# Two mixture-of-experts layers: expert and tile numbers loaded one by one, fewer waits, another order of products, other last groups

## The diff under test

Numbers of experts and tiles are loaded singly, each ahead of the products (or the transfer, or the addition) that use it. In both layers TensorE makes the hidden products ahead of the turn, and ScalarE activates ahead of its copy. Several waits that other waits contain are left out. In the second layer the eight tiles 48 to 55 become two groups of four, and the normalization of a group begins four units after its last unit rather than five.

```diff
 def route(nc, c, ex, shared):
...
+        def expert_of(engine, s):
             return nc.values_load_multi_w_load_instructions(
-                ex.table[0:1, s:s + LOADED], [engine], min_val=0, max_val=ex.n - 1,
+                ex.table[0:1, s:s + 1], [engine], min_val=0, max_val=ex.n - 1,
...
             def turn(s):
                 pe.wait_ge(taken[s % TAKEN], 16 * (s // TAKEN + 1))
-                wait_past(pe, rows_ready, s - TURNS + 1)
+                if 0 < s < 3:
+                    pe.wait_ge(rows_ready, s)
...
-            def output(s, e):
+            def output(s):
+                e = expert_of(mybir.EngineType.PE, s)
...
             for s in range(STEPS):
-                if s % LOADED == 0:
-                    experts = experts_of(mybir.EngineType.PE, s)
+                if s + 2 < STEPS:
+                    hidden(s + 2)
                 if s + 3 < STEPS:
                     turn(s + 3)
-                if s + 2 < STEPS:
-                    hidden(s + 2)
-                output(s, experts[s % LOADED])
+                output(s)
...
             def rows_transposed(s):
                 act.wait_ge(turned, s + 1)
-                if s >= DEEP:
-                    act.wait_ge(hid_made, s - DEEP + 1)
...
             def activate(s):
                 u = s % 2
                 act.wait_ge(hid_made, s + 1)
-                if s >= DEEP:
-                    act.wait_ge(y_made, s - DEEP + 1)
...
             for s in range(STEPS):
+                if s + 2 < STEPS:
+                    activate(s + 2)
                 if s + 3 < STEPS:
                     rows_transposed(s + 3)
-                if s + 2 < STEPS:
-                    activate(s + 2)
...
 def route_pairs(nc, c, ex, pairs, out):
-    S, RING, DEEP, AHEAD, LOAD = UNITS, 12, 4, 2, UNITS_LOADED
-    PORTION, KEEP_AFTER = 8, 5
-    ends = list(range(8, NT - 8 + 1, 8)) + [NT - 4, NT - 2, NT]
+    S, RING, DEEP, AHEAD = UNITS, 12, 4, 2
+    PORTION, KEEP_AFTER = 8, 4
+    ends = list(range(8, NT - 16 + 1, 8)) + [NT - 12, NT - 8, NT - 4, NT - 2, NT]
...
-            def hidden(u, tile):
-                pe.wait_ge(rows_ready, needed(u) + 1)
-                wait_past(pe, hid_ready, u - 2)
+            def hidden(u):
+                tile = tile_of(mybir.EngineType.PE, u)
+                if u == 0 or needed(u) > needed(u - 1):
+                    pe.wait_ge(rows_ready, needed(u) + 1)
...
-            def output(u, expert):
+            def output(u):
+                expert = expert_of(mybir.EngineType.PE, u)
...
             for u in range(S):
+                if u + AHEAD < S:
+                    hidden(u + AHEAD)
                 if u % 2 == 0 and u // 2 + 3 < NT:
                     turn(u // 2 + 3)
-                if u + AHEAD < S:
-                    if (u + AHEAD) % LOAD == 0:
-                        tiles = tiles_of(mybir.EngineType.PE, u + AHEAD)
-                    hidden(u + AHEAD, tiles[(u + AHEAD) % LOAD])
-                output(u, experts[u % LOAD])
+                output(u)
...
             def activate(u):
                 act.wait_ge(hid_made, u + 1)
-                wait_past(act, y_made, u - DEEP + 1)
...
             for u in range(S - AHEAD):
+                activate(u + AHEAD)
                 if u % 2 == 0 and u // 2 + 3 < NT:
                     rows_transposed(u // 2 + 3)
-                activate(u + AHEAD)
...
-            def add_output(u, tile):
+            def add_output(u):
+                tile = tile_of(mybir.EngineType.DVE, u)
```

More of the change, by code:

```diff
@@ L763 @@
 GRP = 4
-GROUPS, TAKEN, LOADED = 2, 8, 4
+GROUPS, TAKEN = 2, 8
 SCORED, EARLY = 6, 20
@@ L773 @@
 FETCHED, HELD = 16, 8
-UNITS_LOADED = 8
 def edges_of_walk():
@@ L835, in prepare_choice @@
         self.group_steps = (TOPK * TOK // GROUPS + self.n * (P - 1)) // P
-        self.table_len = -(-GROUPS * self.group_steps // LOADED) * LOADED
         self.slots, self.gates = choice.slots, choice.gates
@@ L841, in prepare_choice @@
         self.token_no, self.high, self.low = (sb(x, [P, NT * TOPK]) for x in ("token_no", "high", "low"))
-        self.table = sb("table", [1, self.table_len], I32)
+        self.table = sb("table", [1, GROUPS * self.group_steps], I32)
 class Pairs:
@@ L851, in __init__ @@
         self.take = sb("take", [P, NT], I32)
-        padded = -(-UNITS // UNITS_LOADED) * UNITS_LOADED
-        self.experts, self.tiles = sb("experts", [1, padded], I32), sb("tiles", [1, padded], I32)
+        self.experts, self.tiles = sb("experts", [1, UNITS], I32), sb("tiles", [1, UNITS], I32)
         self.until, self.unit_no = sb("until", [P, NEDGE]), sb("unit_no", [P, UNITS])
@@ L1373, in _ @@
             nc.vector.tensor_copy(ex.taken[:, 0, :], token_bank[:, 0:S])
-            nc.vector.memset(ex.table[:, GROUPS * ex.group_steps:], 0)
-            nc.vector.tensor_copy(ex.table[:, 0:GROUPS * ex.group_steps], expert[:, :, :].rearrange("p g s -> p (g s)"))
+            nc.vector.tensor_copy(ex.table[:, :], expert[:, :, :].rearrange("p g s -> p (g s)"))
 def route(nc, c, ex, shared):
@@ L1408, in route @@
         block = ctx.enter_context(nc.Block())
-        def experts_of(engine, s):
+        def expert_of(engine, s):
             return nc.values_load_multi_w_load_instructions(
-                ex.table[0:1, s:s + LOADED], [engine], min_val=0, max_val=ex.n - 1,
-                skip_runtime_bounds_check_because="the choice counts the experts passed and takes the minimum with the last one")[1]
+                ex.table[0:1, s:s + 1], [engine], min_val=0, max_val=ex.n - 1,
+                skip_runtime_bounds_check_because="the choice counts the experts passed and takes the minimum with the last one")[1][0]
         @block.gpsimd
@@ L1429, in _ @@
             for s in range(STEPS):
-                if s % LOADED == 0:
-                    experts = experts_of(mybir.EngineType.SP, s)
+                expert = expert_of(mybir.EngineType.SP, s)
                 if s >= RING:
                     sp.wait_ge(hid_made, s - RING + 1)
-                sp.dma_start(w1_now[s % RING][:, :], flat(ex.w1[:, bass.ds(experts[s % LOADED], 1), :])).then_inc(w1_in[s % RING], 16)
+                sp.dma_start(w1_now[s % RING][:, :], flat(ex.w1[:, bass.ds(expert, 1), :])).then_inc(w1_in[s % RING], 16)
             for r in range(RING):
@@ L1825, in _ @@
             nc.vector.tensor_scalar(at_place[:, :], place_no[:, :], tile_no[:, 0:1], None, ALU.is_equal).then_inc(vector_did, 1)
-            nc.vector.memset(pairs.tiles[:, UNITS:], 0)
-            nc.vector.memset(pairs.experts[:, UNITS:], 0)
-            nc.vector.tensor_copy(pairs.tiles[:, 0:UNITS], tile_of[0:1, :])
+            nc.vector.tensor_copy(pairs.tiles[:, :], tile_of[0:1, :])
             dve.wait_ge(inverted, PARTS)
@@ L1835, in _ @@
             dve.wait_ge(tabled, 1)
-            nc.vector.tensor_copy(pairs.experts[:, 0:UNITS], table_bank[0:1, UNITS:2 * UNITS])
+            nc.vector.tensor_copy(pairs.experts[:, :], table_bank[0:1, UNITS:2 * UNITS])
 def route_pairs(nc, c, ex, pairs, out):
-    S, RING, DEEP, AHEAD, LOAD = UNITS, 12, 4, 2, UNITS_LOADED
-    PORTION, KEEP_AFTER = 8, 5
-    ends = list(range(8, NT - 8 + 1, 8)) + [NT - 4, NT - 2, NT]
+    S, RING, DEEP, AHEAD = UNITS, 12, 4, 2
+    PORTION, KEEP_AFTER = 8, 4
+    ends = list(range(8, NT - 16 + 1, 8)) + [NT - 12, NT - 8, NT - 4, NT - 2, NT]
     starts = [0] + ends[:-1]
@@ L1867, in route_pairs, with expert_of, tile_of @@
         block = ctx.enter_context(nc.Block())
-        def experts_of(engine, u):
+        def expert_of(engine, u):
             return nc.values_load_multi_w_load_instructions(
-                pairs.experts[0:1, u:u + LOAD], [engine], min_val=0, max_val=ex.n - 1,
-                skip_runtime_bounds_check_because="a sum of one-hot places times the experts of the walk")[1]
-        def tiles_of(engine, u):
+                pairs.experts[0:1, u:u + 1], [engine], min_val=0, max_val=ex.n - 1,
+                skip_runtime_bounds_check_because="a sum of one-hot places times the experts of the walk")[1][0]
+        def tile_of(engine, u):
             return nc.values_load_multi_w_load_instructions(
-                pairs.tiles[0:1, u:u + LOAD], [engine], min_val=0, max_val=NT - 1,
-                skip_runtime_bounds_check_because="a count of tiles passed, of which the choice takes the minimum with the last one")[1]
+                pairs.tiles[0:1, u:u + 1], [engine], min_val=0, max_val=NT - 1,
+                skip_runtime_bounds_check_because="a count of tiles passed, of which the choice takes the minimum with the last one")[1][0]
         def gathered(engine, t):
@@ L1907, in _ @@
             for u in range(S):
-                if u % LOAD == 0:
-                    experts = experts_of(mybir.EngineType.SP, u)
+                expert = expert_of(mybir.EngineType.SP, u)
                 wait_past(sp, hid_ready, u - RING + 1)
```

(29 more changed lines are left out.)

## The program it belongs to

```python
def _L0_ffn_ref(...):            # 14 routed experts, 2 chosen, 2 shared
    gates = softmax(xf @ router_w)
    top_v, top_i = top_k(gates, 2)
    masked = ...                 # the two gates, scaled to a sum of 1
    routed = vmap(lambda rw, W1, W2: silu((rms_norm(xf) * rw) @ W1) @ W2)(rms_w, w1, w2)
    return einsum('end,ne->nd', routed, masked) + shared

def _L1_ffn_ref(...):            # 8 experts, 2 chosen
    gates = ...                  # the two largest of softmax(hn2 @ router_w.T)
    hmid = gelu(einsum('th,ehf->tef', hn2, w1))
    return x1 + einsum('tef,efh->th', hmid * gates[:, :, None], w2)
# after each layer: x = _layernorm(x + ffn(x))
```

## The kernel as it stood

| | |
|---|---|
| median of 3 runs | 2051.78 us (2051.22 to 2054.84) |
| profiled execution | 2049.36 us, span 2047.6 us |
| TensorE products busy | 1748.3 us, 85% of the span |
| VectorE busy | 1415.2 us, 69% |
| ScalarE busy | 1336.1 us, 65% |
| GpSimd busy | 1054.3 us, 51% |
| first expert layer's steps | 925 us to 1146 us of the span |
| second expert layer's units | 1840 us to the end |

### Profiler output for the unedited kernel

One profiled execution on the slowest core, in us unless ns is written; L12 is line 12 of the kernel. 1 busy time (PEld: TensorE's weight loads), 2 busy tenths in 40 slices (PEclk: granted clock), 3 DMA queues, 4 the chain that ended last, 5 costly groups with the idle time before them and its releaser, 6 DMA issues. The chain is left out here.

```text
span 2047.6 us, 51460 instructions
## 1 busy us (share of the span) xinstructions
PE 1748.3 (85%) x15928; PEld 1412.1 (69%) x15928; DVE 1415.2 (69%) x5778; ACT 1336.1 (65%) x3320; POOL 1054.3 (51%) x1384
## 2 busy tenths in 40 slices
PE   7799999999999998898999478888769999559884
PEld 6555555555555556788999467777648998438784
DVE  1377878888878785594422279999659888565775
ACT  3588888888888873424455358888658898316553
POOL 2133333333333323117667578887539899717644
PEclk9899999999999998999999789999979999759997
DMA  6889999999999964005576312222231221268542
GB/s 214 279 295 310 316 307 320 313 310 314 308 315 314 309 247 137 29 1 175 167 195 200 100 30 60 60 60 56 45 73 41 54 53 40 45 128 228 173 143 73
DMA packets 222087, 350.07 MB, mean 171 GB/s; under 512 B 56928, under 2 KB 169568, under 8 KB 221312
## 3 DMA queue, kind: packets, MB, share of 16 engines
q1 hardware_dynamic: 187024, 305.34, 47.0%
q0 software_dynamic: 14144, 31.16, 6.2%
q10 hardware_dynamic: 20656, 10.29, 1.7%
HBM read 160.82 MB, written 144.67 MB: 149 GB/s over the span
## 5 line engine op out<-in xcount | busy, mean ns | idle before, releaser
L183 POOL TENSOR_SCALAR_AFFINE_SELECT heads_raw_relative<-heads_raw_relative 128x508 f32<-128x508 f32 x256 | 166.7, 675 | 498.4 <-ACT heads_raw_relative L568 457.6
L568 ACT COPY heads_raw_relative<-heads_rel_bank 128x768 f32<-128x768 f32 x247 | 198.7, 804 | 121.8 <-PE heads_rel_bank L463 121.7
L492 PE MATMUL attend_turn_bank<-ident,attend_score 128*128 128x128 f32 x1536 | 231.0, 286 | 21.2 <-ACT attend_prob_t L574 19.9
L492 PEld LDWEIGHTS attend_turn_bank<-ident,attend_score 128*128 128x128 f32 x1536 | 163.4, 142 | 117.2 <-ACT attend_prob_t L574 68.8
L574 ACT ACTIVATE attend_prob_t<-attend_turn_bank 128x384 f32<-128x384 f32 x512 | 224.9, 500 | 6.2 <-PE attend_turn_bank L492 6.2
L578 ACT ACTIVATE attend_score<-attend_score,attend_extreme 128x128 f32<-128x128 f32 x512 | 215.5, 421 | 9.1 <-DVE attend_extreme L625 8.8
L625 DVE CUSTOM_DVE_ANT_0 attend_score<-attend_score_bank,heads_relative 128x256 f32<-128x256 f32 x512 | 215.1, 420 | 0.0
L622 DVE CUSTOM_DVE_ANT_0 attend_score<-attend_score_bank,heads_relative 128x128 f32<-128x128 f32 x512 | 146.9, 287 | 73.5 <-PE attend_score_bank L463 48.9
L631 DVE TENSOR_SCALAR attend_score<-attend_score,attend_extreme 128x256 f32<-128x256 f32 x512 | 195.7, 382 | 0.0
L1423 POOL DMA_INDIRECT moe_route_rows_sb<-tokens,moe_taken x154 | 145.7, 946 | 70.5 <-PE moe_route_bank L1445 41.2
L463 PE MATMUL attend_score_bank<-heads_qk 32*128 32x256 f32 x1024 | 155.3, 380 | 0.0
(11 more groups left out here) (438 smaller groups left out, 5173.5 us busy)
## 6 DMA issues: line engine op xcount, KB each, us to landing
shear<-heads_raw_relative SPq DMA_DIRECT2D x128, 768.0 KB, 5.2
heads_relative<-shear SPq DMA_DIRECT2D x128, 768.0 KB, 5.6
duo_w_now<-moe_w SPq DMA_DIRECT2D x158, 129.0 KB
moe_route_w_now<-moe_w SPq DMA_DIRECT2D x154, 129.0 KB, 3.0
expert_out<-moe_route_y ACTq DMA_DIRECT2D x38, 256.0 KB
qk_heads<-heads_qk_out SPq DMA_DIRECT2D x32, 256.0 KB, 3.9
heads_qk<-qk_heads SPq DMA_DIRECT2D x128, 64.0 KB
pair_rows<-groups SPq DMA_DIRECT2D x16, 260.0 KB, 7.5
```

Of the source, the lines that this page charges most:

```text
L183: m = nc.gpsimd.affine_select(out=future, in_=future, compare_op=ALU.is_ge, fill=-BIG, base=1 - P, pattern=[[0, QUAD], [1, P - 1]], channe ...
L492: mm = nc.tensor.transpose(bank[:, j * P:(j + 1) * P], score[:, (h - LAG) % RING, j * P:(j + 1) * P], c.ident[:, :])
L568: nc.scalar.copy(raw[:, ring, 2 * half:2 * half + 2, :], r_bank[:, :, 0:W]).then_inc(rel_moved, 1)
```

## A guess before measuring

TensorE set the first layer's pace; the change was to bind it by a ring through ScalarE's copy. 2051.8 + 26 (first layer) + 7 (second-layer loads) - 2.5 (end) gave about 2082 us, range 2060 to 2108 us.

## Measured

The edit cost 3.1% of the run time.

The kernel became slower: 2113.86 us, median of ten runs (2112.03 to 2122.09), against 2052.91 us of the kernel before on the same chips. The ratio is 1.0307, with a 95% interval of 1.0289 to 1.0325, and the two medians are 61 us apart. The profiled execution took 2116.3 us, with a span of 2114.0 us.

A forecast was written before the change was run, and what follows sets the result against it.

The forecast's parts named there:

- The new ring in the first expert layer: First expert layer: hidden products, activation, copy, next hidden products in sequence, 1.29 us a step for 1.00 us, 26 us.
- the weight load behind the copy and the overlap of activation and copy: First layer's step: TensorE's weight load and the overlap of ScalarE's two instructions, taken to cancel within the 1.29 us.
- The split: First layer: about 75 steps lose some 0.29 us each, 22 us; 64 listing steps 4 us; shared-expert steps nothing.
- Single loads hide in the first layer's idle time: First layer, TensorE: single register loads fit into the idle time that the new order leaves, at no cost.
- Single loads in the second layer, put at 7 us: Second layer: about 0.13 us a register, read from VectorE's 1.05 us idle before an addition; 7 us allowed.
- a fixed part: Second layer: possible cost of each load besides its registers, which would add to TensorE and VectorE.
- The end gives back 2.5 us: End of kernel: smaller groups let scatters, backlogged until 2037.54 us, start earlier, giving back about 2.5 us.

## Afterwards

### Why the prediction was too small

The change made the kernel 61 us slower by the medians (2052.9 to 2113.9 us), where 30 us were forecast. The direction and one of the two causes were right; the other cause was seen and mis-sized.

**The new ring in the first expert layer: right.** The forecast was that ScalarE, activating ahead of its copy, makes each step's hidden products wait for the copy behind the last activation, 1.29 us a step for 1.00 us and 26 us in all. After the change the step is 1.36 us, and reversing the two orders alone, with everything else as before, lengthened this layer from 220.3 to 248.6 us in the trace and the kernel by 23 us in the times. The forecast took the weight load behind the copy and the overlap of activation and copy to cancel, and they did, at 0.10 us each. The 0.07 us beyond the sum are the hidden products', whose way to the activation's start grew from 0.64 to 0.72 us. The split held too: with the order alone reversed the first 64 steps, which also list tokens, lost 5.0 us (4 us forecast) and those behind them 23.3 us (22 us forecast).

**Single loads hide in the first layer's idle time: right.** Beside the ring, all the rest of the change adds 2.8 us there (248.6 to 251.4 us). Without the ring, single loads on TensorE alone cost 7.6 us in the trace.

**Single loads in the second layer, put at 7 us: wrong, and the main miss.** The step that failed divided the 1.05 us that VectorE stood idle at an addition with a load of eight by eight, let a register cost 0.13 us however it is loaded, and allowed 7 us for a fixed part. That idle time was no price: it was ended by TensorE's output products, and the load ahead of it took 0.61 us and was over some 0.7 us before the addition began. Nearly all of a single load is its fixed part: the trace records 0.30 us for one register and 0.59 us at the least for eight. A part of it hides behind work under way. What is left of one holds TensorE some 0.2 us (start-to-start of its product sets 0.45 us before, 0.62 to 0.65 us after) and VectorE some 0.2 us at an addition; where a load of eight shows, it costs 0.5 us on either. The second layer went from 20 to 158 loads on VectorE and from 40 to 316 on TensorE, and its units from 180.6 to 218.5 us. Batching both engines' loads again, with all else of the change kept, brought the units to 185.7 us: 32.8 of the 37.9 us. By price, 276 more loads at 0.2 us are 55 us on TensorE (an estimate); part of them filled time in which TensorE had waited before, 19.2 us in the units before and 7.2 us after.

The Trainium skill, "Runtime: NRT & Kernel Launch", section "Instruction fetch mechanics", gives a load of a sequencer register as about 200 ns for each register, also in bulk. This trace does not agree: one register took 0.30 us, and eight took 0.59 us and not eight times the price of one. A price by the page for each register would have seen no difference between eight loads of one and one of eight. The page speaks of loads from HBM, these are from SBUF.

**TensorE's loads set the pace, and VectorE's stood close behind.** With TensorE's loads batched alone the units came to 201.4 us, and TensorE waited 25.3 us for VectorE's additions (3.3 us after the change); with VectorE's alone to 215.6 us. The forecast had treated the two as one cost.

**The end gives back 2.5 us: right as far as it went.** The forecast was that smaller groups let the last scatters start earlier. The last scatter starts 1.71 us after the last rows are ready, not 3.92 us, which is 2.2 us. The whole tail became 4.4 us shorter, because the last rows are also ready 2.2 us sooner after the last products (7.8 us for 10.0 us), which the forecast did not have. With the units back at 185.7 us the tail was still 19.4 us, so the slower units aren't the reason; smaller groups and the earlier normalization were not tried apart.

**The waits left out gave nothing that shows.** In the first layer, with single loads and the old order, the steps took 226.9 us without these waits and 227.9 us with them. With the second layer's loads batched and the first layer's order put back, the kernel was still 0.62% slower than before (interval 0.39% to 0.85%); so the rest of the change, waits left out and smaller groups among it, did not pay for the single loads that remained. The units then still took 5.9 us more than before. TensorE's waits, 25.0 us for 19.2 us, place it at hidden products with a load of eight ahead of them and at VectorE's additions; no run tried why.

The main cause of the outcome is thus two: the order in the first layer, which closes a ring of 1.36 us around a step that took 1.00 us (23 us by the times), and the fixed cost of 414 more register loads in the second, which both TensorE and VectorE pay (30 us by the times: ratio 1.0307 to 1.0160 when both are batched, 0.30 us recorded for one load of one register).

### What to carry to other kernels

Before two instructions in one engine's program are swapped, follow what each waits for and who waits for it: a copy that ran beside a product became a link of a ring when an activation was put ahead of it. Price a register load from SBUF by the load and not by the register (0.30 us for one, 0.59 us at the least for eight in this kernel), and on every engine that issues it; read it from the load's own rows, and not from an idle time that another engine ended. Where a batch is undone on two engines that pace each other, undo and redo it on both before judging: mending one showed 12 us or nothing, mending both 30 us.

### What the runs showed that was not expected

A product set that waits for a load is drawn longer: 0.71 us for 0.61 us. So TensorE's busy share rises as its pace falls. The stretch view of the second layer, before and then after (us, busy us and instructions of PE, PEld, DVE, ACT and POOL, then granted clock, DMA share, GB/s):

```profile
1850.00:2020.00 170.00, 150.73 (x1235) 141.47 (x1235) 124.31 (x482) 104.26 (x351) 97.51 (x100) 1.00 0.56 170
```

```profile
1885.00:2090.00 205.00, 195.37 (x1236) 157.17 (x1236) 128.50 (x494) 100.99 (x351) 102.84 (x105) 1.00 0.47 143
```

Nearly the same number of products, 1235 and 1236, fills 89% of the stretch before (150.73 of 170) and 95% after (195.37 of 205), while the weight loads fall from 83% to 77%. The Trainium skill, "Perfetto Trace Analysis", section "Identifying the Most-Contended Engine", advises to judge TensorE by the floating-point work done and by the share of weight loads, and not by the share of products. This trace agrees about the products; the weight loads' share fell too, but by less than the pace, which fell by 17% (170 us for 205 us).

A single load does not cost the same everywhere, though each is recorded at 0.30 us. With one a step, ahead of the output products of the first layer, 115 more cost 7.6 us: nothing in the 64 listing steps, and 8.0 us in the 89 steps behind them, some 0.1 us for each load added there. With two a unit in the second layer they cost 0.2 us between product sets. That one load hides behind queued products and two close together hide less is a reading of the timelines; no run tried it.
